# Loop rows added on TensorE a group ahead, and sums scaled straight from PSUM, behind two graph-attention layers

### What is the reference?

```python
def gat_conv(x, src, dst, edge_attr, W, ...):
    ...                                   # src, dst get one loop per node
    h = (x @ W).reshape(n, HEADS, C)
    ...
    alpha = exp(alpha - m[dst])
    s = segment_sum(alpha, dst, n)
    alpha = alpha / (s[dst] + 1e-16)
    out = segment_sum(alpha[:, :, None] * h[src], dst, n)
    return out.reshape(n, H) + bias

g  = gat_conv(h, ...) + h
g  = elu(layer_norm(clip(g, -10, 10), n1_w, n1_b))
g2 = gat_conv(g, ...) + g
return elu(layer_norm(clip(g2, -10, 10), n2_w, n2_b))
```

### Which lines change?

TensorE puts the weighted loop rows into the bank of the turned residual, by four further products with the identity. VectorE weights the loop rows a group ahead (`loops`), with the normed rate, and scales the sums from PSUM into a new tile `t` in one operation. The reciprocals are made once for all groups that share a `late` semaphore.

```diff
+        shared = cut(0, 8 * P)
...
         def added(l, g):
-            return -(-NB // 2) + l * NG + g + 1
+            return -(-NB // 2) + 2 * l * NG + min(2 * g + 3, 2 * NG)
+
+        def looped(l, g):
+            return -(-NB // 2) + 2 * l * NG + max(2 * g, 1)
...
                 for j in range(min(4, NB - 4 * g)):
-                    mm = pe.matmul(residual_bank(g)[:, j * P:(j + 1) * P], nodes[0][:, 4 * g + j, :], ident[:, :], start=True, stop=True)
+                    pe.matmul(residual_bank(g)[:, j * P:(j + 1) * P], nodes[0][:, 4 * g + j, :], ident[:, :], start=(j == 0), stop=True, skip_group_check=True)
+                pe.wait_ge(S("rows_sb"), looped(l, g))
+                for j in range(min(4, NB - 4 * g)):
+                    mm = pe.matmul(residual_bank(g)[:, j * P:(j + 1) * P], ident[:, :], nodes[1][:, 4 * g + j, :], start=False, stop=True, skip_group_check=True)
                 mm.then_inc(S("resid"), 1)
...
+            def loops(k, g):
+                part = AL_PART[g]
+                if g == AL_PART.index(part):
+                    of = [b for b in range(NB) if AL_PART[b // 4] == part]
+                    bs = slice(of[0], of[-1] + 1)
+                    v.wait_ge(S(f"late{part}"), 64 + k * 16 * len(of))
+                    step(v.scalar_tensor_tensor(inv[:, bs, :], al[:, bs, 0:H], 1e-16, al[:, bs, H:H2], ALU.add, ALU.add))
+                    step(v.reciprocal(inv[:, bs, :], inv[:, bs, :]))
+                    step(v.tensor_tensor(al[:, bs, H:H2], al[:, bs, H:H2], inv[:, bs, :], ALU.mult))
+                n = len(group(g))
+                r = nodes[1][:, 4 * g:4 * g + n, :].rearrange("p b (h c) -> p b h c", c=C)
+                v.tensor_tensor(r, r, bc(al[:, 4 * g:4 * g + n, H:H2], 3, [P, n, H, C]), ALU.mult).then_inc(S("rows_sb"), 1)
...
                             r = m.rearrange("p b (h c) -> p b h c", c=C)
-                            share, loop = al[:, blocks, 0:H], al[:, blocks, H:H2]
+                            t = shared[:, i % 2 * 4 * P:i % 2 * 4 * P + n * P]
                             if i == 0:
                                 v.wait_ge(S("back_in"), 32 * k)
-                            v.wait_ge(S(f"late{AL_PART[i]}"), 64 + k * 16 * sum(AL_PART[b // 4] == AL_PART[i] for b in range(NB)))
-                            m1 = did(v.scalar_tensor_tensor(inv[:, blocks, :], share, 1e-16, loop, ALU.add, ALU.add))
-                            run(root, 1)
-                            m2 = did(v.tensor_tensor(r, r, bc(loop, 3, [P, n, H, C]), ALU.mult))
-                            run(root, 1)
-                            c.wait(m1)
-                            m1 = did(v.reciprocal(inv[:, blocks, :], inv[:, blocks, :]))
+                                loops(k, 0)
+                            if i + 1 < NG:
+                                loops(k, i + 1)
+                            run(root, 2)
                             if i == 0:
                                 v.wait_ge(S("sum"), NSUP + 1 + k * PAIRS)
-                            c.wait(m2)
-                            v.tensor_tensor(m, m, got, ALU.add).then_inc(S("summed"), 1)
-                            run(root, 1)
+                            v.tensor_tensor(t.rearrange("p (b h c) -> p b h c", h=H, c=C), got.rearrange("p b (h c) -> p b h c", c=C),
+                                            bc(inv[:, blocks, :], 3, [P, n, H, C]), ALU.mult).then_inc(S("summed"), 1)
+                            run(root, 2)
+                            run(last, 1)
+                            run(root, 2)
                             run(last, 1)
                             run(root, 1)
-                            c.wait(m1)
                             v.wait_ge(S("summed"), l * NG + i + 1)
-                            m2 = did(v.tensor_tensor(r, r, bc(inv[:, blocks, :], 3, [P, n, H, C]), ALU.mult))
-                            run(root, 1)
-                            run(last, 2)
-                            run(root, 1)
                             v.wait_ge(S("resid"), l * NG + i + 1)
-                            c.wait(m2)
-                            v.tensor_tensor(m, m, residual_bank(i)[:, 0:n * P].rearrange("p (b f) -> p b f", f=P), ALU.add).then_inc(S("rows_sb"), 1)
+                            v.tensor_tensor(m, t.rearrange("p (b f) -> p b f", f=P), residual_bank(i)[:, 0:n * P].rearrange("p (b f) -> p b f", f=P), ALU.add).then_inc(S("rows_sb"), 1)
```

### Where does the old version spend its time?

One profiled execution on the slowest core, in us unless ns is written; L12 is line 12 of the kernel. 1 busy time (PEld: TensorE's weight loads), 2 busy tenths in 40 slices (PEclk: granted clock), 3 DMA queues, 4 the chain that ended last, 5 costly groups with the idle time before them and its releaser, 6 DMA issues.

```text
span 2125.9 us, 33687 instructions
## 1 busy us (share of the span) xinstructions
PE 1474.9 (69%) x9666; PEld 1102.8 (52%) x9667; DVE 1378.1 (65%) x3854; ACT 695.5 (33%) x1042; POOL 1410.6 (66%) x1497
## 2 busy tenths in 40 slices
PE   5978878878786895656640788866566515788764
PEld 2644433333343894555530677765566505777653
DVE  5835434333344896659987676746589886777548
ACT  2323433333333763457731100001577602000004
POOL 1357777777774601577777777777677777777772
PEclk9998999999998897766655999986555557999975
DMA  4986555555556762045552422221355525222211
GB/s 119 365 294 207 171 156 160 168 148 173 158 159 195 266 237 74 13 148 142 141 128 64 147 53 54 54 52 25 114 136 141 146 68 166 61 53 53 53 44 32
DMA packets 155815, 273.09 MB, mean 128 GB/s; under 512 B 31497, under 2 KB 99874, under 8 KB 147135
## 3 DMA queue, kind: packets, MB, share of 16 engines
q1 hardware_dynamic: 100658, 153.38, 22.5%
q0 software_dynamic: 53344, 114.46, 20.4%
q10 hardware_dynamic: 1722, 4.07, 0.8%
HBM read 194.33 MB, written 77.45 MB: 128 GB/s over the span
## 4 chain that ended last, share of the span: by engine, by line
PE 27%; POOL 21%; DMA 17%; DVE 15%; issue 10%; ACT 8%; SPq 1%; POOLq 0%; ACTq 0%; DVEq 0%
POOL ring L575 10%; PE ps L1060 10%; POOL ring L638 9%; DMA src<-lo_d 9%; PE ps L1075 5%; DVE ring L1917 3%; ACT oh L831 3%; ACT oh L833 3%; DMA v_spill<-ring 2%; DVE node L1282 2%; DMA ring<-kv_table,idx 2%; PE ps L1018 2%; PE ps L978 2%; PE ps L949 2%; DVE wk L1928 2%
## 5 line engine op out<-in xcount | busy, mean ns | idle before, releaser
L638 POOL DMA_INDIRECT ring<-row_table,srcT x832 | 803.8, 966 | 253.6 <-issue 250.5
L1060 PE MATMUL ps<-ring,wk 128*128 128x128 f32 x3328 | 450.1, 292 | 162.0 <-DVE wk L1928 153.1
L1060 PEld LDWEIGHTS ps<-ring,wk 128*128 128x128 f32 x3328 | 412.3, 201 | 199.6 <-issue 198.5
L575 POOL DMA_INDIRECT ring<-kv_table,idx x416 | 393.7, 946 | 128.8 <-issue 122.5
L1928 DVE TENSOR_SCALAR wk<-iota,relbT 128x256 f32<-128x256 f32 x832 | 275.2, 377 | 159.1 <-PE ps L1060 155.1
L1187 PE MATMUL ps<-A,oh 128*128 128x100 bf16 x2496 | 207.2, 270 | 124.1 <-ACT oh L833 120.1
L1187 PEld LDWEIGHTS ps<-A,oh 128*128 128x128 bf16 x2496 | 186.8, 134 | 144.3 <-issue 103.0
L1687 DVE COPY ring<-ps 8x512 f32<-8x512 f32 x103 | 69.9, 679 | 241.3 <-PE ps L978 241.3
L1854 DVE TENSOR_REDUCE weights<-wk 128x800 f32 (+1 forms) x104 | 163.8, 1575 | 0.1
L1018 PEld LDWEIGHTS ps<-ring 128*128 128x128 f32 x832 | 109.2, 205 | 100.9 <-issue 100.9
L858 ACT ACTIVATE ps<-weights 128x512 f32<-128x512 f32 (+1 forms) x8 | 4.1, 515 | 476.7 <-DVE ring L1917 476.7
(11 more groups left out here) (314 smaller groups left out, 2091.8 us busy)
## 6 DMA issues: line engine op xcount, KB each, us to landing
v_spill<-ring SPq DMA_DIRECT2D x26, 1024.0 KB
ring<-v_spill SPq DMA_DIRECT2D x26, 1024.0 KB
src<-lo_d SPq DMA_DIRECT2D x104, 256.0 KB
kv_table<-ring SPq DMA_DIRECT2D x16, 1024.0 KB, 4.6
ring<-row_table,srcT POOLq DMA_INDIRECT x832, 2.5
kv_table<-node SPq DMA_DIRECT2D x8, 1024.0 KB, 5.9
ring<-kv_table,idx POOLq DMA_INDIRECT x440, 4.4
starts_d<-node SPq DMA_DIRECT2D x2, 1664.0 KB
```

The source lines that it names most:

```text
L575: pool.indirect_dma_start(kv_buf[h][:, j, :], None, kv_table, bass.IndirectOffsetOnAxis(ap=idx[:, h * SUP + j:h * SUP + j + 1], axis=0)).t ...
L638: pool.indirect_dma_start(rows[:, s, j, :], None, row_table[l], bass.IndirectOffsetOnAxis(ap=srcT[:, (half * RS + s) * SUP + j:(half * RS ...
L1060: mm = pe.matmul(acc[:, ds(block * P + half * P, P)], onehot[:, half * P:(half + 1) * P], row, start=False, stop=True, skip_group_check=True)
```

### How fast was the old version?

| | before |
|---|---|
| time, median of 3 runs | 2131.41 us (2130.93 to 2131.7) |
| the profiled execution's own time | 2127.77 us |
| its span in the profile | 2125.9 us |
| TensorE busy | 1474.9 us (69%) |
| VectorE busy | 1378.1 us (65%) |
| GpSimd busy | 1410.6 us (66%) |
| ScalarE busy | 695.5 us (33%) |
| mean granted TensorE clock | 0.811 |

### Did it help?

New time over old: 1.0044, so close to no change.

The changed kernel takes 2140.55 us, median of 6 runs (2138.28 to 2144.59), against 2131.47 us before (6 runs): ratio 1.0044, 95% interval 1.0034 to 1.0054, so 9.1 us slower, with 7.2 to 11.5 us as the interval in time. The profiled execution took 2140.88 us.

What follows compares the result with a forecast made beforehand. Bounds: gathers of the loop rates, then a group's step (TensorE's 7.3 us loop in the first layer, VectorE's 6.5 us in the second). Losses of 10 and 2 to 3 us, taken as 10.5 us for the clock: 2142 us, range 2134 to 2149.

Steps and rivals of the forecast that it cites:

- a group starts about 6 us later in each layer: VectorE, both layers: group 1 stands behind the gather only group 2 needed, six groups follow instead of five; about 6 us each.
- a second set of four products on TensorE: TensorE, first layer: 1.9 us more per group, only 1.07 us fits the wait, so a group goes from 7.3 to 8.2 us.
- 4.25 us were charged: First layer, TensorE's second set of products: five groups longer by 0.85 us each.
- this case: First layer: TensorE granted full speed, groups fall back to VectorE, its savings nearly repay the late starts; 2132 us, within 0.2% 0.12.
- two late starts of 6 us less eleven steps at 0.9 us: Both layers, at full clock: VectorE's 0.9 us saving in about eleven steps was to pay back nearly all of both late starts.
- VectorE saves 0.6 to 0.9 us in every group of the second layer: Second layer: one full pass (0.69 us) and small operations leave a 6.5 us VectorE step; five savings of 0.6 to 0.9 us.
- The forecast's 12 to 13 us: Both layers together, at the low clock: 10 us lost in the first, 2 to 3 us in the second.
- the first layer (10 us): First layer: 6 us for the late start and five groups at 0.85 us, so 10 us lost.
- the second (2 to 3 us, where its own terms give 1.5 to 3): Second layer: 6 us late start less five savings of 0.6 to 0.9 us, so 2 to 3 us lost.
- took off 2 us for the clock: First layer: the filled gap may lift TensorE's clock for part of it, so 10.5 us instead of 12 to 13 us.

### Why was the prediction right, and where its terms were not?

The main cause: the 25 node blocks are finished in seven groups, 0 to 6, and the changed kernel is 9.1 us slower (ratio 1.0044) because VectorE now weights the loop rows of a group ahead of the sums of the group before it. So, ahead of group 1, it waits for a semaphore that counts the gathers of the eight blocks of groups 2 and 3, which only group 2 needed. Six groups come after that wait instead of five, and group 2's sums follow it 6.2 us later in each layer. Two runs show it from both sides: the old kernel with only this wait added took 13.5 us longer, and the changed kernel with a semaphore for each group's gathers, so that group 1 goes four gathers sooner, took 2129.9 us, no different from the kernel before (ratio 0.9997, interval 0.9988 to 1.0007).

The forecast was 2142 us, slower, from this mechanism; 2140.55 us was measured. Point by point:

- That a group starts about 6 us later in each layer held. From the end of the gather's wait to group 2's sums it took 1.03 and 1.04 us before, and 7.18 and 7.23 us after: 6.2 us in each layer.
- That a second set of four products on TensorE, which adds the loop rows, would lengthen the groups of the first layer from 7.3 to 8.2 us was wrong. From one finished group to the next (the operation on VectorE that follows ScalarE's bending) they took 7.45, 6.37, 5.92 and 6.74 us. With the added work TensorE ran from 1490.04 us on through residual, loop products and next products with no idle time in its rows, the granted clock went from 0.50 to full (0.97 and 1.00 over the next 20 us), and from 1514 us on its instructions were slow again, after idle gaps of 0.2 to 2.3 us. Before, the clock stood at 0.50 there, with a wait of 1.07 us in each group. The Trainium skill, page "TensorE: Matmul & The Clock Gate", section "Part 1: The HAM clock gate", says that a gate sets the array's clock by how busy TensorE has lately been. The trace agrees in that the clock rose out of unbroken work and fell after idle gaps; its busy share alone does not tell the level, for TensorE was busy 11.85 of 14 us at 0.50 before, and 6.15 of 10 us at 1.00 after. So from group 2's sums on the first layer took 44.2 us instead of 47.1 us: 2.9 us given back where 4.25 us were charged. With the products taken out again the clock rose for some 4 us only, and the same layer took 74.4 us instead of 72.4 us from the first gather on, in one profile each. The forecast had named this case, but held it for the less likely one; it priced it at 2132 us, while its own terms (two late starts of 6 us less eleven steps at 0.9 us) leave 2.1 us of loss, so 2133.5 us.
- That VectorE saves 0.6 to 0.9 us in every group of the second layer was too much. From group 2's sums to group 6's, four steps, it took 25.8 us instead of 26.8 us: 0.25 us a step. Three of the steps were 0.5 to 0.8 us shorter, as forecast. The other was 0.9 us longer (7.37 us instead of 6.46 us): it takes up the last gathers, those of groups 4 to 6, so it waited 0.43 us for them and then made three small dependent operations (0.87 us) before it could weight the rows. The forecast had left that out.
- The sum, from the ends of the waits: 6.2 us later and 2.9 us given back in the first layer, 6.2 us later and 1.0 us given back in the second, with a tail 0.2 us shorter; unrounded, 3.2 and 5.0 us, so 8.2 us. The gathers landed 0.7 and 0.3 us sooner after the first was issued, so 7.2 us in the profile. The forecast's 12 to 13 us charged 7 us too much to the first layer (10 us) and 2 to 3 us too little to the second (2 to 3 us, where its own terms give 1.5 to 3). It then took off 2 us for the clock, to 10.5 us. That the total came out near the measured 9.1 us is in part luck, two misses of opposite sign.

What stays open: the medians differ by 9.1 us, and the two stretches that the change touches (from GpSimd's first gather of the loop rates to the next stage, and to the end) by 7.2 us, the lower end of the interval (7.2 to 11.5 us). Between the two stretches the profiles differ by 0.1 us; ahead of them they differ by 6.1 us, in code that the change leaves alone. So the 2 us were not located.

Nor does any run show that the change is worth something once that wait is gone. With a semaphore for each group on both sides the changed kernel took 2129.9 us and the old one 2126.9 us. Its ratio and the old one's, each to the kernel before, have intervals that overlap, so the size of these 3.0 us is uncertain; in one profile of each it is 2.6 us. Group 2's sums still came 2.0 and 2.8 us later after the first gather, a delay that is there from group 0 on, whose sums still stand behind the gathers of group 1; what follows group 2's sums was 1.7 and 0.5 us shorter.

### What carries over to other kernels?

When an operation is moved a step ahead on an engine that works in program order, what it waits for moves with it: look up what each wait covers; here a semaphore that counted for two groups held up the first until the gathers of the second had landed. Price the move by how much work comes after that wait now, not by the operation saved. Extra matmuls in a stretch at half clock should be priced at both levels of the clock: here the two profiled kernels with the loop products stood at full clock for about 17 and 20 us behind the first layer, counted from group 2's sums on, and the four without them for 4 us or not at all. What in the work decides it was not tested.

### What did the runs show of the hardware?

The added matmuls made the stretch behind the first layer shorter, not longer: 72.4 us with them and 74.4 us without, in one profile each. At full clock the eight instructions that turn a residual took 1.16 us instead of 2.07 us, and the first two of the next layer's products 0.49 us instead of 0.79 us.

The part of the kernel ahead of all changed code took 1456.06 to 1462.12 us, up to the first gather of the loop rates, in the profiled executions of the six kernels (before, after and the four of the experiments), in three of them 1461 us or more. Two single spans (13.2 us apart here) say less than the stretches inside them.
